# Gate and up products of paged experts: one fp32 product or three fp32r products

## What was changed

Gate and up are each made of three fp32r products added in PSUM: high weights by high rows, high weights by low rows, low weights by high rows. High is the value rounded to fp32r, low the rest. ScalarE writes the high parts of the rows and of the weights, VectorE the low part of the rows, GpSimd the low part of the weights. SyncE requests the weights of page n+3 in its step n, between the load of rows n+6 and the store of page n-1; GpSimd no longer requests anything. A PSUM bank of turned rows is now given back by VectorE. Down stays one fp32 product.

```diff
 sync:
         def load(n):
             if n >= RING:
-                sp.wait_ge(xT_done, n - RING + 1)
+                sp.wait_ge(xT_done, n - RING + 2)
...
+        def load_w(n):
+            if n >= RING:
+                sp.wait_ge(yT_ready, n - RING + 1)
+                sp.wait_ge(hidden, n - RING + 1)
+                sp.wait_ge(w_lo, n - RING + 1)
+                sp.wait_ge(w_hi, n - RING + 1)
+            row = sp.value_load(rows[0:1, n:n + 1], min_val=0, max_val=(EXPERTS[0] - 1) * P)
+            sp.dma_start(w[:, n % RING], dram["wpage"][bass.ds(row, P), :]).then_inc(w_loaded[n % RING], 16)
...
-        for n in range(RING + 2):
+        for n in range(3):
+            load(n)
+            load_w(n)
+        for n in range(3, RING + 2):
             load(n)
         for n in range(PAGES):
             if n + RING + 2 < PAGES:
                 load(n + RING + 2)
+            if n + 3 < PAGES:
+                load_w(n + 3)
...
             if n:
                 store(n - 1)
 tensor:
             if n:
-                pe.wait_ge(xT_ready, n)
+                pe.wait_ge(x_lo, n)
...
+        def three(out, n, i):
+            hi, lo = high[:, n % RING, i, :], low[:, n % RING, i, :]
+            nc.tensor.matmul(out, hi, xh[n % 2], start=True, stop=False)
+            nc.tensor.matmul(out, hi, xl[n % 2], start=False, stop=False)
+            return nc.tensor.matmul(out, lo, xh[n % 2], start=False, stop=True)
+
         def gate(n):
-            pe.wait_ge(w_loaded[n % RING], 16 * (n // RING + 1))
-            pe.wait_ge(xT_ready, n + 1)
+            pe.wait_ge(w_lo, n + 1)
+            pe.wait_ge(x_lo, n + 1)
...
-            nc.tensor.matmul(gate_ps[n % 2], w[:, n % RING, 0:P], xT[n % 2][:], start=True, stop=True)\
-                .then_inc(gate_done, 1)
+            three(gate_ps[n % 2], n, 0).then_inc(gate_done, 1)
...
-            nc.tensor.matmul(up_ps[n % 2], w[:, n % RING, P:2 * P], xT[n % 2][:], start=True, stop=True)\
-                .then_inc(up_done, 1)
+            three(up_ps[n % 2], n, 1).then_inc(up_done, 1)
 scalar:
+        def high_w(n):
+            act.wait_ge(w_loaded[n % RING], 16 * (n // RING + 1))
+            if n >= RING:
+                act.wait_ge(up_done, n - RING + 1)
+            nc.scalar.copy(high[:, n % RING].rearrange("p i f -> p (i f)"), w[:, n % RING, 0:2 * P]).then_inc(w_hi, 1)
...
-        copy_xT(0)
-        copy_xT(1)
+        high_w(0)
+        high_w(1)
+        high_x(0)
+        high_x(1)
         activate(0)
         for n in range(PAGES):
             if n:
                 copy_y(n - 1)
             if n + 2 < PAGES:
-                copy_xT(n + 2)
+                high_x(n + 2)
             if n + 1 < PAGES:
                 activate(n + 1)
+            if n + 2 < PAGES:
+                high_w(n + 2)
 vector:
+        def low_x(n):
+            dve.wait_ge(x_hi, n + 1)
...
+            nc.vector.tensor_tensor(xl[n % 2], x_ps[:, :], xh[n % 2].bitcast(F32), ALU.subtract).then_inc(x_lo, 1)
...
         for n in range(PAGES):
+            if n + 2 < PAGES:
+                low_x(n + 2)
             if n:
                 copy_y(n - 1)
 gpsimd:
-        def load(n):
...
+        def low_w(n):
+            pool.wait_ge(w_loaded[n % RING], 16 * (n // RING + 1))
+            pool.wait_ge(w_hi, n + 1)
             if n >= RING:
-                pool.wait_ge(yT_ready, n - RING + 1)
-                pool.wait_ge(hidden, n - RING + 1)
...
+                pool.wait_ge(up_done, n - RING + 1)
+            nc.gpsimd.tensor_tensor(low[:, n % RING].rearrange("p i f -> p (i f)"), w[:, n % RING, 0:2 * P],
+                                    high[:, n % RING].rearrange("p i f -> p (i f)").bitcast(F32), ALU.subtract)\
+                .then_inc(w_lo, 1)
...
-        pool.wait_ge(chain, LISTED)
-        for n in range(RING - 1):
-            load(n)
+        low_w(0)
         for n in range(PAGES):
+            if n + 1 < PAGES:
+                low_w(n + 1)
             scale(n)
-            if n + RING - 1 < PAGES:
-                load(n + RING - 1)
```

More of the change, by code:

```diff
@@ L1969, in expert_pages @@
     RING = 4
-    tables, chain, turned, compact = (sem(n) for n in ("tables", "chain", "turned", "compact"))
+    tables, constants_in = sort_done["padded"]
+    constants_in += 16 * 3
+    chain, compact = sem("chain"), sem("compact")
     x_loaded, w_loaded, stored = ([sem(f"{n}{i}") for i in range(k)] for n, k in
                                   (("x_loaded", RING), ("w_loaded", RING), ("stored", 2)))
-    w_scaled, xT_done, xT_ready = sem("w_scaled"), sem("xT_done"), sem("xT_ready")
+    w_scaled, w_hi, w_lo, xT_done, x_hi, x_lo = (sem(n) for n in ("w_scaled", "w_hi", "w_lo", "xT_done", "x_hi", "x_lo"))
     gate_done, up_done, act_done, hidden, down_done = (sem(n) for n in ("gate_done", "up_done", "act_done", "hidden", "down_done"))
@@ L1979, in expert_pages @@
     y = sb("y", [P, 2, FT, D])
-    xT = [mem.xcT, mem.o_sb]
+    xh = [mem.qk[:, 0, :], mem.kstage[:, 0:2, :].rearrange("p j t -> p (j t)")]
+    xl = [mem.qk[:, 1, :], mem.kstage[:, 2:4, :].rearrange("p j t -> p (j t)")]
+    high, low = (m[:, 0:2 * RING, :].rearrange("p (r i) f -> p r i f", i=2) for m in mem.wu)
     activated = mem.probs[:, 0, :].rearrange("p (n t) -> p n t", n=2)
@@ L2014, in sync @@
         sp.dma_start(pidx[:], dram["pidx"]).then_inc(tables, 16)
-        sp.wait_ge(*sort_done["padded"])
+        sp.wait_ge(tables, constants_in)
         for s, v in sort_done["sorted"]:
@@ L2069, in tensor @@
         pe.wait_ge(chain, CHAIN)
-        nc.tensor.transpose(x_ps[0:32, 0:P], page[:], mem.ident[:]).then_inc(turned, 1)
+        nc.tensor.transpose(x_ps[0:32, 0:P], page[:], mem.ident[:]).then_inc(xT_done, 1)
         pe.wait_ge(chain, LISTED)
@@ L2088, in scalar, with high_x @@
     def scalar(act, beside):
-        def copy_xT(n):
-            act.wait_ge(xT_done, n + 1)
+        def high_x(n):
+            act.wait_ge(xT_done, n + 2)
             if n >= 2:
                 act.wait_ge(up_done, n - 1)
-            nc.scalar.copy(xT[n % 2][:], x_ps[:, :]).then_inc(xT_ready, 1)
+            nc.scalar.copy(xh[n % 2], x_ps[:, :]).then_inc(x_hi, 1)
+        def high_w(n):
[3 more added lines that the diff above has]
+            nc.scalar.copy(high[:, n % RING].rearrange("p i f -> p (i f)"), w[:, n % RING, 0:2 * P]).then_inc(w_hi, 1)
         def activate(n):
@@ L2129, in multiply @@
                                            activated[:, n % 2], ALU.add, ALU.mult).then_inc(hidden, 1)
+        def low_x(n):
+            dve.wait_ge(x_hi, n + 1)
+            if n >= 2:
+                dve.wait_ge(up_done, n - 1)
+            nc.vector.tensor_tensor(xl[n % 2], x_ps[:, :], xh[n % 2].bitcast(F32), ALU.subtract).then_inc(x_lo, 1)
         def copy_y(n):
@@ L2141, in page_table @@
             dve.wait_ge(*sort_done["placed"])
-            dve.wait_ge(tables, 16 * 3)
+            dve.wait_ge(tables, constants_in)
             nc.vector.memset(page[:], 0.0)
@@ L2169, in page_table @@
             nc.vector.tensor_tensor(page[:, 1:2], offset[:], inside[:], ALU.mult).then_inc(chain, 1)
-            dve.wait_ge(turned, 1)
+            dve.wait_ge(xT_done, 1)
             nc.vector.tensor_copy(rows[:], x_ps[0:32, 0:P]).then_inc(chain, 1)
@@ L2189, in vector @@
         page_table()
+        low_x(0)
+        low_x(1)
         multiply(0)
         for n in range(PAGES):
+            if n + 2 < PAGES:
+                low_x(n + 2)
             if n:
@@ L2202, in gpsimd @@
     def gpsimd(pool, beside):
-        def load(n):
+        def low_w(n):
+            pool.wait_ge(w_loaded[n % RING], 16 * (n // RING + 1))
+            pool.wait_ge(w_hi, n + 1)
             if n >= RING:
-                pool.wait_ge(yT_ready, n - RING + 1)
-                pool.wait_ge(hidden, n - RING + 1)
-            row = pool.value_load(rows[0:1, n:n + 1], min_val=0, max_val=(EXPERTS[0] - 1) * P)
-            pool.dma_start(w[:, n % RING], dram["wpage"][bass.ds(row, P), :]).then_inc(w_loaded[n % RING], 16)
+                pool.wait_ge(up_done, n - RING + 1)
+            nc.gpsimd.tensor_tensor(low[:, n % RING].rearrange("p i f -> p (i f)"), w[:, n % RING, 0:2 * P],
+                                    high[:, n % RING].rearrange("p i f -> p (i f)").bitcast(F32), ALU.subtract)\
+                .then_inc(w_lo, 1)
         def scale(n):
```

## The computation

```python
logits = xt @ gate_w.T                                   # xt: 8192 x 128
topk_w, topk_idx = jax.lax.top_k(softmax(logits), 3)
h = jnp.einsum('td,efd->etf', xt, fc1_w) + fc1_b[:, None, :]
xh, g = (h[..., :128], h[..., 128:])                     # up, gate
a = gelu(g, approximate=False) * xh * geglu_mult[:, None, :]
yexp = jnp.einsum('etf,edf->etd', a, fc2_w) + fc2_b[:, None, :]
y = jnp.einsum('etd,te->td', yexp, comb)                 # comb: the three weights of a token
...
```

## Baseline

| what | us |
|---|---|
| time, median of 3 runs (1794.63 to 1801.25) | 1795.24 |
| profiled execution: its time / its span | 1795.12 / 1793.4 |
| stage of the pages, first gate to last down product (core's time line) | 662.5 to 881.1 |
| stretch 668 to 881: TensorE busy / ScalarE / VectorE / GpSimd | 209.42 / 111.83 / 103.74 / 70.84 |
| the same stretch: DMA engines busy, bytes moved | 0.69, 207 GB/s |
| one copy of 128 x 512 out of PSUM: by ScalarE (L2093) / by VectorE (L2135) | 0.58 / 0.69 |
| one multiply by VectorE (L2128) / one of ScalarE's two activations (L2099, L2106) | 0.75 / 0.69 |

### Its profile

The page is one execution under the profiler, slowest core; times in us unless marked ns, Lnnn a source line. Parts: engine busy times, 40 slices in busy tenths (PEclk is TensorE's granted clock), DMA queues, the critical chain, the costliest instruction groups (busy, mean ns, idle before and its releaser), DMA issues. The chain is left out here.

```text
span 1793.4 us, 42510 instructions
## 1 busy us (share of the span) xinstructions
PE 1569.1 (87%) x13077; PEld 1222.5 (68%) x13077; DVE 1278.4 (71%) x3581; ACT 1056.9 (59%) x1906; POOL 946.0 (53%) x1075
## 2 busy tenths in 40 slices
PE   7999999976766749999658999999779999999998
PEld 6888888853333425555347888888667777777776
DVE  3999999976555515544248999998767878787775
ACT  3777777753333315555347777788655665656564
POOL 4444444427777753333366666665135655555554
PEclk9999999998677769999869999999979999999999
DMA  2433334432222237777435555555410101010100
GB/s 80 101 95 94 94 98 101 124 124 85 84 84 71 79 109 209 212 210 212 154 97 127 135 134 137 139 139 133 118 52 19 37 18 36 18 35 18 35 12 24
DMA packets 173371, 173.91 MB, mean 97 GB/s; under 512 B 20912, under 2 KB 137264, under 8 KB 173008
## 3 DMA queue, kind: packets, MB, share of 16 engines
q1 hardware_dynamic: 157008, 135.10, 27.2%
q0 software_dynamic: 16256, 37.51, 7.7%
HBM read 85.24 MB, written 53.74 MB: 77 GB/s over the span
## 5 line engine op out<-in xcount | busy, mean ns | idle before, releaser
L1560 POOL TENSOR_TENSOR ff_hl<-probs,ff_hh 128x512 fp32r<-128x512 f32 x128 | 166.5, 1301 | 199.0 <-ACT ff_hh L1264 199.0
L426 PE MATMUL bank<-qk,wd 128*128 128x256 f32 x1024 | 192.4, 311 | 36.1 <-DVE qk L705 26.2
L889 POOL DMA_INDIRECT parts<-paged,slot_now x192 | 185.7, 967 | 66.8 <-issue 53.3
L1949 POOL DMA_INDIRECT sorted<-s_xn,s_posu x192 | 186.7, 972 | 64.5 <-issue 56.8
L426 PEld LDWEIGHTS bank<-qk,wd 128*128 128x128 f32 x1024 | 142.0, 195 | 60.5 <-issue 34.6
L452 PE MATMUL bank<-kst,qst 128*128 128x256 f32 x1024 | 157.5, 297 | 6.7 <-DVE probs L743 4.0
L580 ACT ACTIVATE probs<-probs 128x1024 f32<-128x1024 f32 x128 | 137.7, 1076 | 36.8 <-DVE probs L743 29.8
L1258 ACT ACTIVATE probs<-bank 128x512 f32<-128x512 f32 x176 | 105.2, 598 | 89.8 <-PE bank L1130 86.7
L452 PEld LDWEIGHTS bank<-kst,qst 128*128 128x128 f32 x1024 | 137.8, 193 | 11.3 <-issue 7.7
L587 ACT COPY probsT<-bank 128x512 f32<-128x512 f32 x256 | 138.9, 600 | 8.6 <-PE bank L465 4.1
L570 ACT CAST kstage<-bank 128x512 fp32r<-128x512 f32 x128 | 75.4, 589 | 107.1 <-PE bank L426 106.8
(11 more groups left out here) (261 smaller groups left out, 4375.7 us busy)
## 6 DMA issues: line engine op xcount, KB each, us to landing
kst<-kstage SPq DMA_DIRECT2D x256, 128.0 KB
p_x<-sorted SPq DMA_DIRECT2D x62, 256.0 KB, 2.7
paged<-p_y SPq DMA_DIRECT2D x62, 256.0 KB, 3.6
p_w<-in_wpage POOLq DMA_DIRECT2D x62, 194.0 KB, 3.6
ctx<-in_ctx SPq DMA_DIRECT2D x64, 128.0 KB
x<-xnew SPq DMA_DIRECT2D x64, 128.0 KB, 2.0
x<-in_x SPq DMA_DIRECT2D x32, 128.0 KB, 2.5
xres<-in_x SPq DMA_DIRECT2D x32, 128.0 KB, 2.4
```

What stands on the lines that cost most here:

```text
L426: last = nc.tensor.matmul(out, mem.stack[:, i, part, 2 * (n % 2) + jj, :], mem.qk[:, part, i * AN:(i + 1) * AN], start=(part == 0), stop=( ...
L889: nc.gpsimd.indirect_dma_start(out=mem.parts[:, h.u, t, k, :], out_offset=None, in_=dram["paged"], in_offset=bass.IndirectOffsetOnAxis(ap= ...
L1560: nc.gpsimd.tensor_tensor(hl[b % LAG], hid[:, n], hh[b % LAG].bitcast(F32), ALU.subtract).then_inc(h_lo, 1)
L1949: nc.gpsimd.indirect_dma_start(out=dram["sorted"], in_=xn[:, g % RING, t, :], in_offset=None, out_offset=bass.IndirectOffsetOnAxis(ap=posu ...
```

## A guess before measuring

TensorE was taken to set the pace in the stage of the pages. From 1795 us, 21 saved on its steps and 4 added (3 at the start, 1 for late landings) gave 1778 us, 1769 to 1794 in 8 of 10.

## Measured

New time over old: 1.0027, so close to no change.

The changed kernel takes 1799.33 us (median of 8 runs, 1798.15 to 1802.94); the kernel before, beside it, 1795.45 us. The ratio is 1.0027, 95% interval 1.0016 to 1.0038: slower by about a quarter of a per cent. The profiled execution has a span of 1797.1 us.

The account below looks back on a forecast made before the run.

Parts of the forecast that it names:

- The saving on TensorE: Stage of the pages: gate and up take 1.38 us instead of 1.72, a step 3.11 instead of 3.45; 21 us over 62 pages.
- The step of the prediction that failed: Page weights' loop: issue, 3.6 us landing and two splits with hand-overs, 5.3 us in sum, fit into 5.8 us.
- A second term: Page weights' loop, which has little slack: late landings were charged 1 us in all.
- That other engines would not bind: Per page, below the 3.11 us step: ScalarE about 2.3 us, VectorE about 2.1 plus some early extra, GpSimd 1.3.
- VectorE's extra work on the places of the tokens' rows: Stage of the pages: VectorE has some 0.7 us more in the first sixteen steps.
- The strongest way to the other side: SyncE's queue: weights land in 5.5 us, loop 7.2 us in two steps, step 3.8 us, about 1820 us; slower had 0.10.
- the 3 us forecast: Start of the page stage: weights queue behind sorted rows, ScalarE waits for two pages of weights before splitting rows; costs 3 us.

## Looking back

### Why the prediction was wrong

**The saving on TensorE was right in size, but TensorE stopped setting the pace.** The forecast was a step of 3.11 us in place of 3.45, from three fp32r products at 0.69 us for one fp32 product at 0.86. With a fifth weight buffer, each request one page earlier and the work unchanged, the step measured 3.13 us in every one of fifty steps with TensorE full, and the kernel took 1777.98 us against 1793.62 for the kernel before, ratio 0.9912. The Trainium skill, FP8 and Floating Point Precision, section TensorE Precision Notes, counts four passes for a true fp32 product. The trace has 0.86 against 0.23 us for one fp32r product, a factor of 3.7, which agrees.

**The main cause: the round of the page weights is longer than the steps that it has.** With four buffers, the weights of page n+3 are requested when page n-1 has been copied, must land and now must also be split, before gate n+3 (the gate product of page n+3). This round measured 6.5 us (1.91 to the request, 3.20 landing, 0.54 and 0.73 for the two parts, 0.1 of hand-overs). The copy that starts it ends 3.67 us after gate n, so three steps need at least 10.2 us: 3.4 a step. Late landings raise it to 3.46 on average, the same as the 3.45 that the fp32 products had needed. The saving of 21 us forecast for the steps did not appear for this reason alone, since one more buffer brings the step to 3.13 us.

**The step of the prediction that failed is the price of the request.** It saw the round and said that 5.3 us would fit into 5.8 us: a landing of 3.6 us, and 1.7 us for the issue and the two splits with their hand-overs. The 5.8 was right (5.72 measured with TensorE full, from the end of a copy to the gate). The landing was priced too high (3.20 measured). The splits were priced at 1.0 us (0.35 and half of 1.30), which leaves at most 0.7 us for the request, put in as its issue alone. With hand-overs the splits took 1.37 us, but the request took 1.91: SyncE serves its list in order, requests the rows of page n+6 first, and takes 1.1 us from one request to the next even with nothing to wait for. With a request after 0.7 us the measured parts would add up to 5.3 us, an estimate, and fit. With the weights' request put ahead of the rows' request it came after 0.94 us, the mean step fell from 3.48 to 3.30, and the kernel took 1788.45 us against 1793.62.

**A second term was too small as well, that of the late landings.** The prediction charged 1 us for them in all. With the weights requested first, the steps of pages 8 to 58 still took 9.2 us more than 3.13 us each, and 8.3 us of it stand in steps whose weights took 3.9 to 5.1 us to land.

**Neither half of the change is at fault alone.** With one fp32 product and SyncE requesting the weights the step stayed at 3.45 us (1792.04 against 1793.62, ratio 0.9995): the request was as late, but no split follows it. With three products and GpSimd requesting the weights it was 3.45 us too (1793.96 against 1793.62, ratio 1.0001): GpSimd asked 1.41 us after the buffer was free and the landing took 3.6 us, again too long with a split behind it.

**That other engines would not bind was right.** With the fifth buffer ScalarE, VectorE and GpSimd were busy 125, 134 and 78 of 185 us while TensorE was full, so the bank of turned rows, given back later by VectorE, was not waited for. One reading was off without effect: VectorE's extra work on the places of the tokens' rows, put at 0.7 us in the first sixteen steps, runs through thirty-two (676 to 784 in the kernel before), at 0.6 us a step.

**The strongest way to the other side was the right one, and it got a chance of one in ten.** It named the weights' round on SyncE's queue, but by a landing of 5.5 us. It came by way of the request, and so it only ate up the saving: no loss per step, and slower only by the ends. (A time within 0.5% of before had been given 0.15.) Its 3.8 us a step would also have been too much: a round of 7.2 us behind the 3.67 us spreads over three steps, so an estimate is 3.6 us. At the start, the first down product came 2.7 us later after the first request for rows than before, close to the 3 us forecast; as the sort ended earlier in that execution, 1.8 us of it show in its time line. The last step took 8.08 us in place of 5.21, which was not forecast: the last weights now stand on SyncE ahead of the next attention's constants and those ahead of the last stores, so that VectorE's copy waits 8.30 us for a store (5.91 before). In the profile the last down product is 5.1 us later and the span 3.7 us longer. How much of this a median over many runs keeps is open, since SyncE's requests with one fp32 product showed no loss (ratio 0.9995), though their last step took 7.07 us.

### What to carry to other kernels

When the engine that sets the pace gets faster, add up each buffer's whole round again (buffer freed, request, landing, what is done to it before use) and hold it against the steps that the ring gives, with the issuing engine's place in line as a term of its own, not only the issue. A round that just fits at the median doesn't fit with landings that scatter by a microsecond or two; one more buffer, with each request a page earlier, was the remedy here. On an engine that issues its requests in turn it is worth putting the urgent one first, above all when each reads its address from a table.

### What the runs showed of the hardware that was not expected

SyncE needs 1.1 us from one request to the next if each reads its row number first, though the issue takes 0.33. At the start of the stage, with nothing to wait for, its requests in the changed kernel stand so (the last two lines are what it does for the row number of the weights: instruction, number, shortest, median and longest in ns):

```profile
655.64 0.34 SPq L2009 DMA_DIRECT2D p_x<-sorted  x1
656.75 0.34 SPq L2019 DMA_DIRECT2D p_w<-in_wpage  x1
657.86 0.33 SPq L2009 DMA_DIRECT2D p_x<-sorted  x1
...
L2018 SPq TENSOR_LOAD <-p_rows x62: 262/272/501, 656.0 to 870.1; - x62
L2018 SPq FUSED_REGOPS  x62: 152/152/159, 656.3 to 870.4; - x62
```

A store, which reads nothing, follows a request after 0.38 us (761.33 to 761.71 in the changed kernel), so an estimate for the read and what belongs to it is 0.7 us. The read itself, TENSOR_LOAD, takes 0.27 us of that at the median and the register arithmetic behind it 0.15; shorter instructions and the gaps between them make the rest. The Trainium skill, DMA: Bandwidth & Descriptors, section Latency and other measured facts, gives `tensor_load` a floor of about 600 ns. The trace does not agree with it: the shortest of 62 took 0.26 us.

Landings on SyncE's one queue scatter, and the gap between requests does not explain it. With the weights' request ahead of the rows', 17 weight requests that came at most 2.9 us after the weight request before them landed in 3.9 us on average (3.0 to 5.1), and 22 that came over 3.4 us after it landed in 2.6 us (2.2 to 4.0). But with five buffers the requests came just as unevenly (2.8 to 4.0 us apart, though the steps were all 3.13 us), and there 14 after a short gap landed in 3.3 us and 14 after a long one in 3.15; all took 2.8 to 3.9 us. What happens in the queue between is not shown by these runs.
